# Passes by src with the table in three BF16 parts and 38 tiles from TensorE; last groups tile by tile; Pool only gathers behind attention

## The diff under test

It does five things. (1) In a pass by src the table in SBUF is split into three BF16 parts (high, middle, low; ScalarE rounds, DVE subtracts), the one-hot rows are BF16, and each product becomes three BF16 matmuls into the same PSUM tile. (2) `PICKS` has 38 groups, from group 9 to 96, in place of 28 from group 0 on; the own-term products start 12 groups later. (3) In all seven passes the last group's four gathers have a semaphore each, are waited for and stored tile by tile; the last but one is stored by itself. (4) The last five tiles of a table are stored as four and one. (5) Behind attention Pool only gathers: its multiplication and addition go to DVE, and the sum of three parts to TensorE by products with the identity, DVE adding the PSUM result to X.

```diff
-            hot_rows, diag, node_of, key = carve(YBASE, ((2, NT, P), F32), ((2, P), F32), ((NG,), F32), ((NT,), F32))
+            high, hot_rows, diag, node_of, key = carve(YBASE, ((NT, D), BF16), ((2, NT, P), BF16), ((2, P), F32), ((NG,), F32), ((NT,), F32))
...
+                        if i == 0:
+                            eng.wait_ge(lows, NT)
...
-                                last = eng.matmul(made_ps[:, i % 4, 0:D], hot_rows[0:n, i % 2, j, :], AGG[0:n, j, :], start=j == 0, stop=j == NT - 1)
+                                for k, part in enumerate((high[0:n, j, :], lower(j)[0:n, 0, :], lower(j)[0:n, 1, :])):
+                                    last = eng.matmul(made_ps[:, i % 4, 0:D], hot_rows[0:n, i % 2, j, :], part,
+                                                      start=j == 0 and k == 0, stop=j == NT - 1 and k == 2)
...
+                    def take_high(g, q, turn):
+                        for j in split_tiles(g):
+                            eng.activation(high[:, j, :], AGG[:, j, :], ACT.Copy).then_inc(highs, 1)
+
+                    def take_middle(g, q, turn):
+                        for j in split_tiles(g):
+                            eng.wait_ge(rests, j + 1)
+                            eng.activation(lower(j)[:, 0, :], RES[:, j % (2 * SPLIT), :], ACT.Copy).then_inc(mids, 1)
...
+                            eng.tensor_tensor(RES[:, j % (2 * SPLIT), :], AGG[:, j, :], high[:, j, :], ALU.subtract).then_inc(rests, 1)
...
+                            eng.tensor_tensor(lower(j)[:, 1, :], RES[:, j % (2 * SPLIT), :], lower(j)[:, 0, :], ALU.subtract).then_inc(lows, 1)
...
-                    picking = [(lay_out, 7), (one_hots, 5)] if picks else []
+                    picking = [(take_rest, 1), (take_low, 0), (lay_out, 7), (one_hots, 5)] if picks else []
...
+                            landed = tails[k].sem if g == NG - 1 else got[q].sem
                             eng.indirect_dma_start(slot(g, k), None, T,
-                                                   bass.IndirectOffsetOnAxis(ap=index[:, t:t + 1], axis=0)).then_inc(got[q].sem, 16)
+                                                   bass.IndirectOffsetOnAxis(ap=index[:, t:t + 1], axis=0)).then_inc(landed, 16)
...
+                        elif g == NG - 1:
+                            for k in range(GT):
+                                eng.wait_ge(linked, g * GT + (k + 9))
+                                eng.dma_start(PRC[:, g * GT + k:g * GT + k + 1, :], O[:, g % OB, k:k + 1, :]).then_inc(stored[g % OB // 2], 16)
...
+        CHUNKS = [slice(k, k + NODE_UNROLL) for k in range(0, NT - NODE_UNROLL, NODE_UNROLL)] + [slice(NT - NODE_UNROLL, NT - 1), slice(NT - 1, NT)]
...
-                    for k in range(NT // u):
-                        eng.wait_ge(weighed, k + 1)
-                        eng.tensor_tensor(by_head(C, k), by_head(C, k), share(2, k), ALU.mult).then_inc(pooled, 1)
-                        eng.wait_ge(pooled, 2 * k + 1)
-                        eng.tensor_tensor(X[:, chunk(k), :], X[:, chunk(k), :], C[:, chunk(k), 0:D], ALU.add).then_inc(pooled, 1)
...
+                            for n, part in enumerate((YW, AGW, C)):
+                                last = eng.matmul(across[:, t % 3, 0:D], ident[:, :], part[:, t, 0:D], start=n == 0, stop=n == 2)
...
+                        for n, part in enumerate((YW, AGW, C)):
+                            c.inc(eng.tensor_tensor(by_head(part, k), by_head(part, k), share(n, k), ALU.mult))
...
-                        c.inc(eng.tensor_tensor(by_head(YW, k), by_head(YW, k), share(0, k), ALU.mult))
-                        c.link(eng.tensor_tensor(by_head(AGW, k), by_head(AGW, k), share(1, k), ALU.mult))
-                        c.link(eng.tensor_tensor(YW[:, T, 0:D], YW[:, T, 0:D], AGW[:, T, 0:D], ALU.add))
-                        eng.wait_ge(pooled, 2 * k + 2)
-                        c.link(eng.tensor_tensor(X[:, T, :], X[:, T, :], YW[:, T, 0:D], ALU.add))
+                        for t in range(k * u, (k + 1) * u):
+                            eng.wait_ge(summed, t + 1)
+                            eng.tensor_tensor(X[:, t, :], across[:, t % 3, 0:D], X[:, t, :], ALU.add).then_inc(added, 1)
...
-        PICKS = [g for g in range(NG) if g * 28 // NG != (g - 1) * 28 // NG]
+        PICKS = [9 + i * 87 // 37 for i in range(38)]
...
-                edge_pass(f"e{5 + l}", BYSRC, (ALU.add, ALU.max), LOWE, False, own_term_beside(DF3[:, l]), picks=PICKS)
+                edge_pass(f"e{5 + l}", BYSRC, (ALU.add, ALU.max), LOWE, False, own_term_beside(DF3[:, l], after=12), picks=PICKS)
```

More of the change, by code:

```diff
@@ L156, in build @@
         gathered = [Gathered(top.enter_context(nc.semaphore(f"gathered_{k}"))) for k in range(DEEP)]
+        tails = [Gathered(top.enter_context(nc.semaphore(f"tail_{k}"))) for k in range(GT)]
         def sb(name, shape, dt=F32):
@@ L1207, in _ @@
                     def _(eng):
-                        for k in range(NT // u):
-                            eng.wait_ge(done, u + (k + 1) * u)
+                        for at in CHUNKS:
+                            eng.wait_ge(done, u + at.stop)
                             for src, dst in tables:
-                                eng.dma_start(dst[k * u * P:(k + 1) * u * P, :].rearrange("(t p) d -> p t d", p=P),
-                                              src[:, k * u:(k + 1) * u, :]).then_inc(stored, 16)
-                        eng.wait_ge(stored, NT // u * 16 * len(tables))
+                                eng.dma_start(dst[at.start * P:at.stop * P, :].rearrange("(t p) d -> p t d", p=P),
+                                              src[:, at, :]).then_inc(stored, 16)
+                        eng.wait_ge(stored, len(CHUNKS) * 16 * len(tables))
             if gather is not None:
@@ L1263, in edge_pass, with split_tiles, lower @@
             pick_of = {g: i for i, g in enumerate(picks)}
+            assert NG - 1 not in pick_of
             CH, BITS = 5, NT // 5
-            hot_rows, diag, node_of, key = carve(YBASE, ((2, NT, P), F32), ((2, P), F32), ((NG,), F32), ((NT,), F32))
+            high, hot_rows, diag, node_of, key = carve(YBASE, ((NT, D), BF16), ((2, NT, P), BF16), ((2, P), F32), ((NG,), F32), ((NT,), F32))
+            SPLIT, RES = 3, GW[:, :, :, :].rearrange("p l k d -> p (l k) d")
+            def split_tiles(g):
+                return range(g * SPLIT, min((g + 1) * SPLIT, NT))
+            def lower(j):
+                return AGW_BASE[:, j * RW:j * RW + D].bitcast(BF16).rearrange("p (k d) -> p k d", k=2)
             def dmas(g):
-                return sum(GT - (k in pick_of) for k in range(g % sets, g + 1, sets))
+                return sum(GT - (k in pick_of) for k in range(g % sets, min(g, NG - 2) + 1, sets))
             with Stage(nc, name) as st:
@@ L1277, in edge_pass @@
                     keyed, laid, spread, hots, used = (st.sem(n) for n in ("keyed", "laid", "spread", "hots", "used"))
+                    highs, rests, mids, lows = (st.sem(n) for n in ("highs", "rests", "mids", "lows"))
                     rows_ps = st.stack.enter_context(nc.psum_tensor(f"{name}_pr", [P, 2, 512], F32))
@@ L1350, in move @@
                     def move(g, q, turn):
-                        got[g % sets].arrived(eng, dmas(g))
+                        if g < NG - 1:
+                            got[g % sets].arrived(eng, dmas(g))
                         for h in range(2):
@@ L1355, in move @@
                             for k in range(2):
+                                if g == NG - 1:
+                                    tails[2 * h + k].arrived(eng, 1)
                                 last = eng.activation(bank[:, k * D:(k + 1) * D], slot(g, 2 * h + k), ACT.Copy,
@@ L1358, in move @@
                             last.then_inc(moved, 1)
+                    def take_high(g, q, turn):
[5 more added lines that the diff above has]
+                            eng.activation(lower(j)[:, 0, :], RES[:, j % (2 * SPLIT), :], ACT.Copy).then_inc(mids, 1)
                     early, late = beside_on("scalar", eng)
-                    steps = [*early, *([(move, 0)] if weighted else []), *late]
+                    splitting = [(take_high, 2), (take_middle, 1)] if picks else []
+                    steps = [*early, *splitting, *([(move, 0)] if weighted else []), *late]
                     if steps:
@@ L1373, in link @@
                             if not weighted:
-                                if k == 0:
+                                if g == NG - 1:
+                                    tails[k].arrived(eng, 1)
+                                elif k == 0:
                                     got[g % sets].arrived(eng, dmas(g))
@@ L1412, in _, with take_rest, take_low @@
                         eng.wait_ge(keyed, 2)
-                    picking = [(lay_out, 7), (one_hots, 5)] if picks else []
+                    def take_rest(g, q, turn):
+                        for j in split_tiles(g):
```

(88 more changed lines are left out.)

26 lines of the change are left out of this document (14 added, 12 removed).

## The program it belongs to

```python
for l in range(3):                                   # fourth block
    xi, xj = x[src], x[dst]
    e = relu((xj - xi) @ thetas[l].T + xi @ phis[l].T)
    agg = segment_max(e, src)                        # empty segments: 0
    mu, var = agg.mean(axis=0), agg.var(axis=0)
    x = relu((agg - mu) * rsqrt(var + eps) * gammas[l] + betas[l])
# third block, attention: alpha = softmax over the edges of a dst and the node itself
out = segment_sum(Wh[src] * alpha, dst)
```

## Baseline

| | |
|---|---|
| median | 5926.73 us |
| profiled execution | 5933.02 us, its span 5931.3 us |
| mean granted TensorE clock | 0.651 |
| busy: PE, DVE, ACT, POOL | 2749.2, 3289.7, 1026.8, 3257.3 us |
| first pass by src (3925 to 4497 us) | about 572 us |
| its stretch 4200 to 4340 us: granted clock, moved | 0.82, 187 GB/s |
| one-hots of these passes (L1406) | 420, mean 814 ns |
| nodes behind attention, 3812 to 3920 us: busy DVE, PE, ACT, POOL | 80.83, 39.39, 32.75, 28.40 us |

### Its profile

How to read it: one execution, slowest core, us unless ns; L and a number is a source line. 1 busy time by engine, 2 the same in 40 slices (tenths; PEclk the granted TensorE clock), 3 DMA queues, 4 the chain that set the end, 5 groups by cost and what they waited for, 6 DMA issues and landing times. The chain is left out here.

```text
span 5931.3 us, 43701 instructions
## 1 busy us (share of the span) xinstructions
PE 2749.2 (46%) x11566; PEld 1985.7 (33%) x11566; DVE 3289.7 (55%) x9285; ACT 1026.8 (17%) x2639; POOL 3257.3 (55%) x3361
## 2 busy tenths in 40 slices
PE   5111054444634445454441000268766777677774
PEld 4110042222422223221121000156555655466554
DVE  5577444444544445477775777555553455445554
ACT  3223223333233333100011111120001000010002
POOL 4556545555355553566636666346653666536662
PEclk8555575555755556666676555578877887788786
DMA  3445524444244441355524555225543455435552
GB/s 108 155 158 186 176 91 155 166 159 155 93 152 157 168 158 61 118 170 177 176 100 142 189 182 189 78 98 185 182 166 106 160 191 176 166 99 179 184 183 92
DMA packets 266264, 887.61 MB, mean 150 GB/s; under 512 B 68539, under 2 KB 104744, under 8 KB 221992
## 3 DMA queue, kind: packets, MB, share of 16 engines
q0 software_dynamic: 157728, 428.39, 24.6%
q1 hardware_dynamic: 108296, 456.51, 19.9%
HBM read 438.85 MB, written 445.80 MB: 149 GB/s over the span
## 5 line engine op out<-in xcount | busy, mean ns | idle before, releaser
L1312 POOL DMA_INDIRECT WORK<-table,SRCI x1376 | 1315.3, 956 | 1050.9 <-issue 469.3
L1312 POOL DMA_INDIRECT WORK<-table,BYSRC x1092 | 1063.4, 974 | 762.4 <-issue 470.9
L1338 PE MATMUL e_pm<-ARENA 128*128 128x256 f32 (+1 forms) x4200 | 1105.6, 415 | 324.9 <-issue 321.2
L1338 PEld LDWEIGHTS e_pm<-ARENA 128*128 128x128 f32 (+1 forms) x4200 | 861.0, 209 | 545.8 <-issue 431.2
L1389 DVE SCALAR_TENSOR_TENSOR WORK<-WORK,NST,e_mv 128x256 f32<-128x256 f32 x1173 | 562.7, 480 | 481.2 <-issue 298.7
L1389 DVE SCALAR_TENSOR_TENSOR WORK<-WORK,LOWE 128x256 f32<-128x256 f32 x1288 | 626.4, 486 | 97.3 <-remote 23.3
L1356 ACT ACTIVATE e_mv<-WORK,WE 128x256 f32<-128x256 f32 x1176 | 485.9, 457 | 319.4 <-DVE WORK L1389 230.5
L1732 POOL DMA_INDIRECT WORK<-table_attention,SRCI x392 | 373.5, 953 | 200.3 <-issue 116.6
L898 PE MATMUL e_rb<-ARENA 98*128 98x128 bf16 x392 | 114.7, 292 | 758.5 <-ACT ARENA L914 676.5
L1389 DVE SCALAR_TENSOR_TENSOR WORK<-WORK,LOWE,e_pm 128x256 f32<-128x256 f32 x84 | 40.3, 480 | 710.5 <-remote 372.9
L898 PEld LDWEIGHTS e_rb<-ARENA 98*128 98x128 bf16 x392 | 95.6, 244 | 776.5 <-ACT ARENA L914 686.3
(11 more groups left out here) (386 smaller groups left out, 5342.2 us busy)
## 6 DMA issues: line engine op xcount, KB each, us to landing
edge_results<-WORK SPq DMA_DIRECT2D x343, 1024.0 KB
edge_results_attention<-WORK SPq DMA_DIRECT2D x98, 544.0 KB
table<-ARENA SPq DMA_DIRECT2D x35, 640.0 KB, 3.2
WORK<-table,SRCI POOLq DMA_INDIRECT x1376
WORK<-table,BYSRC POOLq DMA_INDIRECT x1092
WORK<-table_attention,SRCI POOLq DMA_INDIRECT x392
table_attention<-ARENA SPq DMA_DIRECT2D x5, 660.0 KB
ARENA<-table,SRCI POOLq DMA_INDIRECT x192
```

The costliest lines, as they stand in the source:

```text
L1312: eng.indirect_dma_start(slot(g, k), None, T, bass.IndirectOffsetOnAxis(ap=index[:, t:t + 1], axis=0)).then_inc(got[q].sem, 16)
L1338: last = eng.matmul(made_ps[:, i % 4, 0:D], hot_rows[0:n, i % 2, j, :], AGG[0:n, j, :], start=j == 0, stop=j == NT - 1)
```

## Measured

Change in run time: +4.0%.

The changed kernel takes 6150.7 us (median of 8 runs, 6132.17 to 6167.91) against 5916.95 us before (8 runs): ratio 1.0395, 95% interval 1.0375 to 1.0415. It is slower by 234 us, where 246 us less were forecast. The profiled execution has a span of 6153.1 us and a mean granted clock of 0.651, the same as before.

The account below looks back on a forecast made before the run. The prediction took TensorE to bound the passes by src: 72 us less each, three times, 216 us. With about 20 for tails and stores and about 10 behind attention, 5927 less 246 gave 5681 us, range 5590 to 5800.

Parts of the forecast that it names:

- Such an instruction goes every 0.22 us at the upper clock level ... and every 0.56 us in a lower stretch.: Passes by src: float32 product spacing by clock level, 11 to 28 us a pick; BF16 picks 8 to 16 us.
- its 500: Forecast time in us of each pass by src after the change, 72 less than before.
- 30 that the forecast held for waits: Passes by src: allowance within the 500 us a pass for some waits in stretches at the low clock.
- Pool issues 354 gathers, 442 us, and keeps pace.: Passes by src: Pool's gathers at 1.25 us each take 442 us, below TensorE's some 450 us for 38 picks.
- With the first picks only at group 9 ... start and tail of 20 us.: Passes by src: 20 us for start and tail, counted within the 500 us a pass.
- The small terms: Tails in seven passes and split last store of the tables, about 20 us; work behind attention, about 10 us.
- The way to slower that was named: Passes by src: BF16 weight loads before 75 matmuls, 0.3 us apiece, 855 us a pass, about 6,700 us; slower 0.03.

## Looking back

### Why the prediction was wrong

**The main cause.** While Pool issues a long unbroken run of gathers, the other engines can fall into stretches in which their instructions start singly or in short bursts that stand 0.7 us or a multiple of it apart. The passes by src wait for TensorE, which makes the tile of some groups (a pick) by products instead of a gather. The change gave TensorE 38 picks a pass in place of 28, started it 70 us into the pass in place of 5, and gave each pick 75 BF16 products in place of 50 float32 instructions, which such a slow stretch holds up all the same. The three passes went from 1706 to 1966 us together, 260 us more, or 87 us a pass: 65 by the later start, 26 by a longer way from the first product to the last, less 4 of the tail. In this pair of traces 36 us were gained ahead of them. With a quarter of the gathers and all else as changed, the three passes took 1212 us and the kernel 5389.4 us, with no slow stretch at all. That is what the changed picks cost when Pool's runs don't disturb them. The whole gathers need 442 us a pass by themselves, 1326 us in three, so of the 754 us between 1212 and 1966 some 640 at most are there to be won with all rows gathered.

**"Such an instruction goes every 0.22 us at the upper clock level ... and every 0.56 us in a lower stretch."** This is the step that failed. The 0.56 us were read as the price of the lower clock level. So the clock was taken for the only thing that slows a pick, and 75 BF16 products of 0.11 us (upper level) to 0.21 us (lower level, scaled from the 0.32 us of 392 columns) for 8 to 16 us. These two prices were right. But 0.56 us was the mean of eleven instructions at the end of a stretch in which single ones stood 2.1 to 2.9 us apart. The rows of the kernel before that lie between the two that were read show it (start us, us, instruction, count, idle before):

```profile
4211.07 0.38 PE L1338 MATMUL e_pm<-ARENA 128*128 128x256 f32 x1 [1.05 <-issue]
4213.18 0.58 PE L1338 MATMUL e_pm<-ARENA 128*128 128x256 f32 x1 [1.73 <-issue]
4216.00 0.59 PE L1338 MATMUL e_pm<-ARENA 128*128 128x256 f32 x1 [2.23 <-issue]
4218.10 0.59 PE L1338 MATMUL e_pm<-ARENA 128*128 128x256 f32 x1 [1.52 <-issue]
4220.97 0.59 PE L1338 MATMUL e_pm<-ARENA 128*128 128x256 f32 x1 [2.27 <-issue]
4223.76 0.59 PE L1338 MATMUL e_pm<-ARENA 128*128 128x256 f32 x1 [2.21 <-issue]
```

The spacing does not depend on the type: float32 instructions, BF16 products, and BF16 products with two in three left out stand on the same grid in most of their gaps, up to 2.9 us; and so do DVE's instructions of 256 and of 640 columns. A pick was forecast at 8 to 16 us with a mean of 12, 38 of them at 450 us; from first to last product it measured 15.3 us, 575 to 585 us in all, and 8.7 us where the slow stretches were absent. Of the 155 us by which a pass missed its 500, this is 129; start and tail are 56 (below), less 30 that the forecast held for waits.

The granted clock follows, it does not lead. Around one slow stretch of the changed kernel (4214 to 4231 us) and the fast one behind it the windows read:

```profile
4214.00:4231.00 17.00, 7.90 (x36) 3.79 (x34) 2.90 (x6) 0.00 (x0) 10.92 (x12) 0.66 0.48 158
4231.00:4247.00 16.00, 16.00 (x119) 12.93 (x119) 14.31 (x26) 0.00 (x0) 7.59 (x8) 0.83 0.35 119
```

A mean of 0.66 says that the clock stayed at its upper level, 2.4 GHz, for the first third, with TensorE already slow, and fell to 1.2 GHz behind that. The Trainium skill, "TensorE: Matmul & The Clock Gate", Part 1, says that the throttled state is the default and that activity releases it; this agrees, the idle gaps take the clock down, and it rises again in the dense work that follows. The lower level alone is far cheaper: behind the next slow stretch, still at 0.50, fourteen products took 0.23 us each.

```profile
4263.07 3.26 PE L1363 MATMUL e_pm<-ARENA 128*128 128x256 bf16 x14 [0.81 <-issue]
```

**"Pool issues 354 gathers, 442 us, and keeps pace."** Pool's cadence of 1.25 us held. But Pool was taken as a bystander that only has to be fast enough. It is the disturber: in the changed kernel it resumes, TensorE goes slow some 9 us later, DVE gets no tile, Pool fills its six groups and stops, and about 3 us later TensorE is fast again; then it all repeats, about every 33 us. A slow stretch begins when TensorE has made about 80 matmuls since Pool's restart (medians 79 before, 80 after), which took float32 instructions 19 us and takes BF16 products 9. So products that are cheaper but more in number meet it sooner. That fits how little cheaper picks brought against the kernel before: with two in three products left out the three passes still took 1699 us, 7 less than the 1706 of before, and with 28 BF16 picks the kernel took 5918.8 us, 1.0037 of before.

**"With the first picks only at group 9 ... start and tail of 20 us."** This term was mis-sized: start and tail measured 70 and 6 us, 76 in all. The first product waits until the last of the 25 tiles is split, which DVE and ScalarE do in step with DVE's chain over nine groups, three tiles in each. It came 70 us into the pass, with 42 of them a named wait of TensorE for the last subtraction, and DVE and ScalarE were themselves on the 0.7 us grid for a part of it. With a quarter of the gathers it came 40 us in, and with float32 and no splitting 25 us in. Since TensorE binds the pass, this idle time is lost outright. It is also why 38 picks in float32 (6067.0 us) beat 38 in three BF16 parts (6150.7 us), although the latter take slightly less time each.

**The small terms** (30 us for the tails, the split stores and the work behind attention) were right in kind, and their size stays open. Behind attention 15 us were gained where 10 were forecast, and about the same in every run with that code (109 to 116 us in place of 129.9). For tails and stores 20 us were forecast in all; the 21 us ahead of the passes by src come from one pair of traces. With the passes by src put back to float32 and 28 tiles the kernel took 5886.9 us against 5897.1 before, 0.997 (0.9941 to 1.0): 10 us, and by the interval anything from 0 to 35.

**The way to slower that was named**, BF16 weights loading visibly at 0.3 us apiece, is not what happened: in the fast phases 50 products took 5.62 us and no load showed. (Its sum, three passes of 855 us in place of 572 and the 30 us of the small terms, comes to about 6,750 us, not 6,700.)

**What stays open** is through what Pool's run reaches the other engines. The bytes of the gathers are excluded, with a quarter of them at 6139.2 us; so are those of the stores, with an eighth of them at 6155.2 us. Letting Pool be only 3 groups ahead did not help, 6116.8 us, since its runs got no shorter. What is left is the number or the density of the gathers: their issuing on Pool, or their packets and descriptors; no run separates these. The constant count of about 80 matmuls looks as if TensorE used up some stock that is not refilled while Pool issues without a break; that is an inference from the counts, and what the stock would be is not shown. Every run here was recorded by the profiler instruction by instruction, and none shows whether the recording has a part in it. The instruction stream does not fit: the Trainium skill, "Runtime: NRT & Kernel Launch", Instruction fetch mechanics, has the sequencer fetch blocks of 256 instructions by DMA ahead of need. The trace agrees with the blocks, one packet of 16384 bytes every 192 to 312 instructions of TensorE (matmuls and loads of weights) in the first pass by src before and after, but the slow stretches after begin anywhere from 16 to 266 instructions behind such a packet, and none began with a quarter of the gathers although every packet was still fetched. That the passes before, whose gathers have the same cadence, have no such stretches on TensorE fits the count: there TensorE makes at most 77 matmuls beside an unbroken run of gathers. No run put this to the test, such as one with fewer matmuls per run of Pool and all gathers kept.

### What to carry to other kernels

Where an instruction's spacing has two values, look at the rows between them before calling the slower one a clock: start times on a common grid, on several engines, with no named releaser, were here the sign of an engine that was kept from starting, and a cheaper type did not shorten those gaps. Count the instructions, too: the slow stretches set in after the same number of matmuls in both kernels, after twice the time in one. When one engine is the bound and another runs ahead of it into its buffers, take the second's work away once and measure; here three quarters of the gathers were worth 761 us against the changed kernel, and leaving them out said more than all variants of the products. And work that must be complete before the bound engine's first instruction costs its full length, 65 us more a pass here, even if the engines that do it are idle enough.

### What the runs showed of the hardware

While Pool issues gathers back to back (1.25 us each), TensorE, DVE and ScalarE can fall into a state in which instructions start singly or in short bursts, 0.70 us or a multiple of it apart. On TensorE it mostly set in 19 us behind Pool's restart with float32 products and 9 us with BF16 ones, each time after about 80 matmuls, and it mostly ended 3 to 5 us behind Pool's stop. It does not need a TensorE that is busy all the time, it shows with gathers of 256 bytes a row as with those of 1 KB, and with stores cut to an eighth. In the attention pass, where TensorE has no work, DVE shows it; this is the changed kernel (start us, us, instruction, count, idle before):

```profile
3184.16 0.48 DVE L1915 SCALAR_TENSOR_TENSOR WORK<-WORK,NST,att_g 128x256 f32<-128x256 f32 x1 [1.51 <-DVE WORK L1915]
3184.86 0.48 DVE L1915 SCALAR_TENSOR_TENSOR WORK<-WORK,NST,att_g 128x256 f32<-128x256 f32 x1 [0.22 <-DVE WORK L1915]
3185.56 0.48 DVE L1915 SCALAR_TENSOR_TENSOR WORK<-WORK,NST,att_g 128x256 f32<-128x256 f32 x1 [0.22 <-DVE WORK L1915]
```

Steps of 0.70 us, where a step of the chain takes 0.51 us elsewhere. BF16 products of 128x128 by 128x256 ran at 0.11 us each at the upper clock level, 75 in 8.45 us, with every load of weights hidden.
